# Two-layer transformer on one core: the last heads of each attention taken by TensorE from the copied sums, tokens by halves, and the last attention's keys split during the first one

## What was changed

- For the heads of the last pass or passes (one head for the cross attentions, a pair for the short ones) the sums no longer go through DMAs: TensorE multiplies `acc_out` itself by a small matrix that holds the head's rows of the output weights, once for each of the four partition groups, and ones for the denominator. Layer 1 has no output weights, and a unit matrix stands in their place. VectorE divides and adds the result. The other heads are divided and multiplied during the last pass.
- Layer norm, turning, projection, split and stores go by halves of 512 tokens; the queries' and keys' jobs of the short attentions are interleaved, expert and feed-forward units are ordered by halves, and the result is stored in two pieces.
- The 13 key blocks of cross1 are projected as extra items among the maxima items of cross0's passes 16 to 28, copied by VectorE, and split and stored from GpSimd's side. Their first four stagings are issued after self1's last scores.

The core of the diff:

```diff
-    k_mode = "masked" if a.masked else "aside" if a.keys > 2 * BANK else "plain"
-    k_jobs = [("k", k_mode, c, min(BANK, a.keys - c)) for c in range(0, a.keys, BANK)]
+    k_jobs = [("k", "masked" if a.masked else "plain", c, min(BANK, a.keys - c)) for c in range(0, a.keys, BANK)]
     q_jobs = [("q", "plain", c * BANK, BANK) for c in range(HALVES)]
-    a.jobs = k_jobs + q_jobs
+    if a.masked:
+        a.jobs = k_jobs + q_jobs
+    elif a.cross:
+        a.jobs, a.early_jobs = q_jobs, k_jobs
+    else:
+        a.jobs = [job for pair in zip(k_jobs, q_jobs) for job in pair]
     a.n_k_jobs = len(k_jobs)
     a.v_banks = [(t, min(4, a.key_tiles - t)) for t in range(0, a.key_tiles, 4)]
...
+    a.half_step = 10
+    a.early_from, n = 16, len(a.max_units)
+    early = {(a.early_from + 2 + i) * n + 4: i for i in range(early_jobs)}
+    a.items, a.items_with = [], [0]
+    for v in range(a.n * n):
+        if v in early:
+            a.items.append(("key", early[v]))
+        a.items.append(("max", v))
+        a.items_with.append(len(a.items))
+    a.key_item = {i: k for k, (kind, i) in enumerate(a.items) if kind == "key"}
+    a.job_banks = [i % 3 for i in range(ceil_div(keys, BANK) + HALVES)] if masked else [6, 0]
     return projection_plan(a)
...
+    cross0 = cross_plan("cross0", 6404, masked=True, early_jobs=13)
...
+        early_whole, early_rest = (z[:, b * 4:(b + 1) * 4].rearrange("p t d -> p (t d)") for b in range(2))
+        early_parts = xn[:].rearrange("p t d -> p (t d)")[:, 0:3 * BANK // 2].bitcast(BF16).rearrange(
+            "p (t n) -> p t n", t=3)
...
+            loads.append((late_out["cross0"][32 * g:32 * g + E, 0, 0:D], io["L0_xattn_Wproj"][(H - 1) * E:H * E, :]))
+            head = H - 2 + g // 2
+            loads.append((late_out["self0"][32 * g:32 * g + E, g // 2, 0:D], io["L0_ffn_Wo"][head * E:(head + 1) * E, :]))
...
+                def store_early(i):
+                    _, _, c0, n = cross1.early_jobs[i]
+                    sp.wait_ge(sem("early_split"), i + 1)
+                    sp.dma_start(cross1.k_dram[:, :, c0:c0 + n].rearrange("a p c -> p a c"),
+                                 early_parts[:, :, 0:n]).then_inc(sem("early_stored"), DMA)
...
-                def load_out(first, last):
-                    rows = slice(first * E, last * E)
+                def load_out(half):
+                    rows = slice(0, (H - 2) * E)
                     for kind, dst in enumerate((o_parts, den_parts)):
-                        sp.dma_start(dst[rows], a.o_dram[:, kind, rows].rearrange("g p q -> p g q")
-                                     ).then_inc(sem(a.name + "_out_in"), DMA)
+                        sp.dma_start(dst[rows, half::HALVES], a.o_dram[half::HALVES, kind, rows].rearrange("g p q -> p g q")
...
+                    if 1 <= j < a.n - 1:
                         store_out(j - 1)
-                sp.wait_ge(sem(a.name + "_acc_free"), (a.n - 2) * 4 * DMA)
-                load_out(0, H - 2)
-                store_out(a.n - 1)
-                sp.wait_ge(sem(a.name + "_acc_free"), a.n * 4 * DMA)
-                load_out(H - 2, H)
+                    if a.n - 3 <= j < a.n - 1:
+                        sp.wait_ge(sem(a.name + "_acc_free"), j * 4 * DMA)
+                        load_out(j - (a.n - 3))
             for a in attentions:
-                store_parts(a, 0, a.n_k_jobs)
                 if a is cross0:
...
+                if a is self1:
+                    sp.wait_ge(sem("self1_scores"), 2 * len(self1.all_steps) + self1.n)
+                    sp.wait_ge(sem("early_stored"), cross1.n_k_jobs * DMA)
+                    for j in range(cross1.ring):
+                        stage_keys(cross1, j)
+            result = out.rearrange("a (t p) d -> p (a t) d", p=P)
...
-                    if mode == "aside":
-                        pool.wait_ge(sem("split_part1"), a.jobs_before + i + 1)
-                        if i >= SPLITS:
-                            pool.wait_ge(sem("split_part2"), a.jobs_before + i - SPLITS + 1)
-                            pool.wait_ge(sem("split_part3"), a.jobs_before + i - SPLITS + 1)
-                        nc.gpsimd.tensor_tensor(a.rest[:, b, 0:n], a.whole[:, b, 0:n], a.parts[:, b, 0, 0:n],
-                                                ALU.subtract).then_inc(sem("split_rest"), 1)
...
+                def split_early(i):
+                    n = cross1.early_jobs[i][3]
+                    whole, rest, parts = early_whole[:, 0:n], early_rest[:, 0:n], early_parts[:, :, 0:n]
+                    pool.wait_ge(sem(a.name + "_max_read"), a.key_item[i] + 1)
+                    if i >= 1:
+                        pool.wait_ge(sem("early_stored"), i * DMA)
+                    link(nc.gpsimd.tensor_copy(parts[:, 0, :], whole))
+                    link(nc.gpsimd.tensor_tensor(rest, whole, parts[:, 0, :], ALU.subtract))
+                    link(nc.gpsimd.tensor_copy(parts[:, 1, :], rest))
+                    nc.gpsimd.tensor_tensor(parts[:, 2, :], rest, parts[:, 1, :],
+                                            ALU.subtract).then_inc(sem("early_split"), 1)
...
-                        act.wait_ge(sem("attended"), 2 * attentions.index(a))
                     nc.scalar.activation(acc_out[:], ps[:, ACC_BANK, :],
...
+            def ln_stats(b, src):
+                tiles = range(b * QT, (b + 1) * QT)
+                for t in tiles:
                     last = nc.vector.bn_stats(stats[:, t, :], src[:, t, :])
                 link(last)
-                for t in range(NT):
+                for t in tiles:
                     last = nc.vector.bn_aggr(mean_var[:, t, :], stats[:, t, :])
                 link(last)
-                nc.vector.tensor_scalar(var_eps[:], mean_var[:, :, 1], EPS, None,
-                                        ALU.add).then_inc(sem("ln_variance"), 1)
-                dve.wait_ge(sem("ln_std"), count["ln"])
-                link(nc.vector.reciprocal(rstd[:], std[:]))
-                for t in range(NT):
+                half = slice(b * QT, (b + 1) * QT)
+                nc.vector.tensor_scalar(var_eps[:, half], mean_var[:, half, 1], EPS, None,
+                                        ALU.add).then_inc(sem(f"ln_variance{b}"), 1)
+            def ln_apply(b, dst, src, gain=None, bias=None):
+                count[b] += 1
+                half = slice(b * QT, (b + 1) * QT)
+                dve.wait_ge(sem(f"ln_std{b}"), count[b])
+                link(nc.vector.reciprocal(rstd[:, half], std[:, half]))
+                for t in range(b * QT, (b + 1) * QT):
                     last = nc.vector.tensor_scalar(dst[:, t, :], src[:, t, :], mean_var[:, t, 0:1], rstd[:, t:t + 1],
                                                    ALU.subtract, ALU.mult)
                 if gain is not None:
                     link(last)
-                    link(tt(dst[:], dst[:], W[gain][:].unsqueeze(1).to_broadcast([P, NT, D]), ALU.mult))
-                    last = tt(dst[:], dst[:], W[bias][:].unsqueeze(1).to_broadcast([P, NT, D]), ALU.add)
-                last.then_inc(sem("ln_out"), 1)
-                dve.wait_ge(sem("ln_out"), count["ln"])
-            def turned():
+                    link(tt(dst[:, half], dst[:, half], W[gain][:].unsqueeze(1).to_broadcast([P, QT, D]), ALU.mult))
+                    last = tt(dst[:, half], dst[:, half], W[bias][:].unsqueeze(1).to_broadcast([P, QT, D]), ALU.add)
+                last.then_inc(sem(f"ln_out{b}"), 1)
+                dve.wait_ge(sem(f"ln_out{b}"), count[b])
...
+                def take_key(k, i):
+                    n = cross1.early_jobs[i][3]
+                    dve.wait_ge(sem(a.name + "_max_scores"), k + 1)
+                    if i >= 1:
+                        dve.wait_ge(sem("early_split"), i)
+                    nc.vector.tensor_copy(early_whole[:, 0:n],
+                                          ps[:, A_BANK + 2 * (k % 2), 0:n]).then_inc(sem(a.name + "_max_read"), 1)
                 def join_maxima(j):
...
+                rows = slice(0, (H - 2) * E)
+                o, den = o_parts[rows], den_parts[rows]
                 for half in range(HALVES):
+                    dve.wait_ge(sem(a.name + f"_out_in{half}"), 2 * DMA)
+                    link(tt(den[:, half, :], den[:, half, :], den[:, 2 + half, :], ALU.add))
                     tt(o[:, half, :], o[:, half, :], o[:, 2 + half, :], ALU.add)
-                    summed = tt(den[:, half, :], den[:, half, :], den[:, 2 + half, :], ALU.add)
...
+            def add_late(a, nth, b, bank, dst, done):
+                heads = late_out[a.name].shape[1]
+                per_bank = 2 // heads
+                dve.wait_ge(sem(a.name + "_late"), nth + 1)
+                banks = ps[:, bank:bank + QT // per_bank, 0:2 * (D + 1)]
+                tiles = banks.rearrange("p b (k c) -> p b k c", k=2)
+                rec = late_rec[:].rearrange("p t s e -> p (t s e)")[:, 0:QT * heads].rearrange(
```

(174 more changed lines are left out.)

484 lines of the change are left out of this document (250 added, 234 removed).

## The program it belongs to

```python
# cross0: x attends to ctx with a padding mask; x = attention @ Wproj + bproj
qp = (q @ Wq) * scale; kvp = kv @ Wkv
attn = softmax(where(mask, finfo.min, qp @ k.T)); x = (attn @ v) @ Wproj + bproj
# self0 + experts: z = layer norm; top-2 of 8 experts
xn = layer_norm(x, g1, b1); x = x + softmax(q @ k.T / sqrt(8)) @ v @ Wo
xn2 = layer_norm(x, g2, b2); x = x + sum_e cw_e * (relu(xn2 @ W1_e) @ W2_e)
# self1 (causal), cross1 (to ctx, no mask), feed forward; each followed by a layer norm
x = layer_norm(mha(x, x, causal) + x, g1, be1)
x = layer_norm(x + mha(x, ctx), g2, be2)
x = layer_norm(x + relu(x @ Wf1 + bf1) @ Wf2 + bf2, g3, be3)
# experts with a shared one: softmax router, top 2, silu(x @ gate) * (x @ up), down
```

## The kernel as it stood

| | us |
|---|---|
| median of 3 runs | 2822.0 (2814.44 to 2823.01) |
| profiled execution, its own time | 2820.49 |
| span of its trace | 2818.9 |
| TensorE busy | 2377.8 (84%) |
| VectorE busy | 2337.7 (83%) |
| ScalarE busy | 2154.4 (76%) |
| GpSimd busy | 250.3 (9%) |
| 1792 reductions of maxima in the cross attentions (VectorE) | 1888.8, 1.113 each |
| last `acc_out` copy of cross1 starts | 2704.05 |

### Profiler output for the unedited kernel

The page is one execution under the profiler, slowest core; times in us unless marked ns, Lnnn a source line. Parts: engine busy times, 40 slices in busy tenths (PEclk is TensorE's granted clock), DMA queues, the critical chain, the costliest instruction groups (busy, mean ns, idle before and its releaser), DMA issues.

```text
span 2818.9 us, 58993 instructions
## 1 busy us (share of the span) xinstructions
PE 2377.8 (84%) x23115; PEld 748.0 (27%) x23115; DVE 2337.7 (83%) x2590; ACT 2154.4 (76%) x4095; POOL 250.3 (9%) x684
## 2 busy tenths in 40 slices
PE   3499999999999996498458827999999999999955
PEld 2222222222222221122222213222222222222223
DVE  7599999999999993597446438999999999999825
ACT  3189999999999996299116733999999999999941
POOL 4001101001000001000010040000000100000000
PEclk8699999999999998599669957999999999999987
DMA  4211111111111100210121131111111111111000
GB/s 140 72 31 42 35 50 44 31 40 31 28 41 30 29 19 5 68 40 23 34 68 40 51 107 38 29 41 29 29 41 29 30 41 29 31 40 28 6 5 8
DMA packets 75974, 109.23 MB, mean 39 GB/s; under 512 B 16964, under 2 KB 55672, under 8 KB 75704
## 3 DMA queue, kind: packets, MB, share of 16 engines
q1 hardware_dynamic: 73912, 101.10, 12.4%
q0 software_dynamic: 1792, 4.37, 0.9%
HBM read 73.93 MB, written 22.42 MB: 34 GB/s over the span
## 4 chain that ended last, share of the span: by engine, by line
PE 66%; DVE 18%; ACT 6%; SPq 4%; issue 3%; DMA 3%; POOL 1%; ACTq 0%; POOLq 0%; DVEq 0%
PE ps L1308 65%; DVE maxima L1122 12%; ACT probs L925 4%; ACT probs L881 1%; DVE maxima L1077 1%; SPq L452 1%; DVE scratch L1001 1%; POOL probs L661 1%; SPq L521 1%; DMA o_self<-acc_out 1%; DMA q_stages<-q_cross 1%; PE ps L1316 0%; DVE stats L1006 0%; DVE z L1016 0%; POOL probs L657 0%
## 5 line engine op out<-in xcount | busy, mean ns | idle before, releaser
L1122 DVE TENSOR_REDUCE maxima<-ps 128x1 f32<-128x920 f32 x1792 | 1888.8, 1113 | 102.5 <-PE ps L1308 102.5
L925 ACT ACTIVATE probs<-ps 128x512 f32<-128x512 f32 (+1 forms) x3264 | 1761.2, 594 | 146.6 <-PE ps L1308 146.2
L1308 PE MATMUL ps<-probs,v_stage 128*16 128x256 f32 x14208 | 1158.9, 393 | 0.6 <-ACT acc_out L914 0.4
L1308 PE MATMUL ps<-k_stages,q_stages 64*128 64x460 bf16 (+2 forms) x4032 | 756.3, 373 | 192.2 <-DMA q_stages<-q_cross 68.0
L1308 PE MATMUL ps<-q_stages,k_stages 64*128 64x512 bf16 (+1 forms) x3712 | 725.3, 381 | 46.0 <-ACT probs L881 18.6
L1308 PEld LDWEIGHTS ps<-k_stages,q_stages 64*128 64x128 bf16 x4032 | 193.4, 93 | 1050.0 <-issue 510.2
L1308 PEld LDWEIGHTS ps<-probs,v_stage 128*16 128x16 f32 x14208 | 236.8, 94 | 410.8 <-issue 361.4
L1077 DVE TENSOR_REDUCE maxima<-ps 128x2 f32<-128x1024 f32 (+1 forms) x224 | 240.1, 1108 | 96.1 <-PE ps L1308 92.1
L881 ACT ACTIVATE probs<-ps 128x512 f32<-128x512 f32 x448 | 224.1, 554 | 67.3 <-PE ps L1308 66.2
L1308 PEld LDWEIGHTS ps<-q_stages,k_stages 64*128 64x128 bf16 x3712 | 187.3, 93 | 279.1 <-ACT probs L925 69.8
L1001 DVE TENSOR_TENSOR scratch<-scratch 128x512 f32<-128x512 f32 x14 | 15.2, 1134 | 155.4 <-DMA scratch<-acc_out 91.1
(11 more groups left out here) (211 smaller groups left out, 916.2 us busy)
## 6 DMA issues: line engine op xcount, KB each, us to landing
q_stages<-q_cross SPq DMA_DIRECT2D x256, 48.0 KB, 4.6
k_stages<-k_cross SPq DMA_DIRECT2D x64, 150.2 KB
k_stages<-k_cross SPq DMA_DIRECT2D x64, 150.0 KB
k_cross<-probs SPq DMA_DIRECT2D x24, 384.0 KB, 2.7
scratch<-acc_out SPq DMA_DIRECT2D x512, 16.0 KB
k_stages<-k_cross SPq DMA_DIRECT2D x64, 100.1 KB
k_stages<-k_cross SPq DMA_DIRECT2D x64, 100.0 KB
q_stages<-q_self SPq DMA_DIRECT2D x32, 192.0 KB
```

The lines of the kernel that those rows point to most:

```text
L925: return nc.scalar.activation(probs[0:m, probs_slot(a, j, i), :], ps[0:m, b_bank(a, use), :], ACT.Exp, scale=float(E) ** -0.5)
L1122: nc.vector.tensor_reduce(maxima[:, at, seg:seg + 1], ps[:, A_BANK + 2 * (g % 2):A_BANK + 2 * (g % 2) + 2, 0:a.segment], AX_XY, ALU.max).t ...
L1308: return nc.tensor.matmul(out_, lhsT, rhs, start=start, stop=stop)
```

## Forecast, written ahead of the run

VectorE's maxima were taken to bound the cross attentions, and a serial chain the unsaturated stretches around the change. Removed -120, added +18 and +3, net -99: 2723 us, range 2700 to 2748.

## Measured

Run time went down by 3.2%.

The changed kernel takes 2730.4 us (median of 4 runs, 2728.58 to 2731.16), against 2821.3 us before: a ratio of 0.9681, with a 95% interval from 0.9664 to 0.9698. The kernel is 90.9 us faster. The traces account for 92.2 us (spans 2818.9 and 2726.7 us).

A forecast was written before the change was run, and what follows sets the result against it.

The forecast's parts named there:

- most of the 79.5 us: Between self1's copy and cross1's first product: mostly thirteen key blocks going through TensorE, ScalarE and GpSimd before the norm.
- about 12 for the halves after self0: After self0: 12 us from the halves and from two early expert products, within the -30.
- -22, -30, -43 and -25 us: Time removed after cross0, self0, self1 and from cross1's last copy to the end; sum -120.
- The mechanism: Around the change nothing is saturated; a serial chain counts, from the last copy of the sums to the first score product.
- forecast about 15: After cross0: the late product needs only the copy, so x should be complete about 15 us earlier.
- 7 were forecast for the halves: After cross0: halved norms and stores that begin with the first half's queries give some 7 us more.
- 18 were forecast: After self0: about 18 us from the late heads, within the -30.
- a chain of 36 us: After self1, copy to cross1's first product with keys split and staged beforehand: 36 us instead of 79.5, so -43.
- VectorE's maxima set the pace: Inside the cross attentions VectorE's maxima set the pace; in cross0 VectorE reduces nearly without idle time.
- 1.4 us a key block: In cross0: two banks alternate, so each of thirteen key blocks costs more than its copy, perhaps 1.4 us: +18.
- The feared way to the other side: Passes 16 to 28 wait 8 us or more for GpSimd, early finishing stalls TensorE: 2835 us; slower given 0.02.
- The +3 us for late products: Late products in the short attentions' last passes, GpSimd work and more transfers add 3 us.

## Looking back

### Why the prediction was right, and which terms it missed

In what follows a gap is the time from the start of the last copy of an attention's sums to the first copy of the next attention, or to the end of the kernel.

**Main cause of the measured 91 us.** The last head of each attention no longer goes out through DMA, back, and through a full-width division before the tokens are complete. From the last copy of the sums to complete tokens there were 19.5, 25.4, 31.2 and 17.9 us in the four gaps, 94.0 together, and there are 3.2, 13.0, 7.3 and 2.9, 26.3 together. These 68 us are the largest part of the 109 us by which the gaps shrank; about 5 of them belong to the keys, since with the keys' part alone the count after self1 went from 31.2 to 26.0. Timeline of the kernel before: the store, the division and the product after cross0, then the last addition after self0, self1 and cross1.

```profile
1106.55 5.29 SPq L496 DMA_DIRECT2D scratch<-acc_out  x8
1113.21 4.03 DVE L1001 TENSOR_TENSOR scratch<-scratch 128x512 f32<-128x512 f32 x3 [45.80 <-DMA scratch<-acc_out]
1117.27 3.35 DVE L1156 RECIPROCAL scratch<-scratch 128x512 f32<-128x512 f32 x1
1121.40 2.07 PE L1308 MATMUL ps<-w_o_cross,attT 128*128 128x128 f32 x8 [14.44 <-DVE attT L1001]
...
1370.47 0.69 DVE L1001 TENSOR_TENSOR z<-ps,z 128x512 f32<-128x512 f32 x1 [1.57 <-PE ps L1308]
...
1647.67 0.69 DVE L1001 TENSOR_TENSOR z<-ps,z 128x512 f32<-128x512 f32 x1 [0.16 <-PE ps L1599]
...
2721.22 0.69 DVE L1001 TENSOR_TENSOR z<-ps,z 128x512 f32<-128x512 f32 x1 [0.61 <-PE ps L1599]
```

Until VectorE had the sums back 7.3, 12.0, 10.9 and 7.3 us went by, 37.5 of the 94.0; the rest was division, product and additions. How much of this is shown by a run of its own: with only the store put back ahead of the late product, the gaps grew by 8.5 us after cross0 and by 7.5 after cross1, and by -0.1 after self0. The 5.3 us after self1 came mostly from the key loads, which then stood behind that store; the tokens were complete only 0.8 us later. So 16 us of the 68 are shown by putting back, and the load back and the division were not put back by themselves; that they made up the rest is read from the timelines. The two other parts bound it from the other side: the keys alone were worth 10.7 us and the early turning of the first half 13.0, which leaves about 67 of the 90.9 us for the last heads and for reorderings that were not tested apart.

**The keys' part is worth 10.7 us.** With only the early keys added to the kernel before, the time was 2809.9 us, ratio 0.9963 (0.9951 to 0.9976): 24 us less in the gap after self1, 14 us more in cross0. The forecast said that most of the 79.5 us from self1's last copy to cross1's first product (79.3 by its rows) were the key blocks, and this step was wrong: the thirteen blocks ran beside the last heads' round trip, and only what they stuck out behind it, with the key staging, could be won.

**Turning the first half early is worth about 12 us.** Making TensorE wait for both norms before the first turning cost 13.0 us in the time (one run) and 11.4 us by pieces, with every instruction kept. Projection, split and stores by halves were not undone by that. The forecast had about 12 for the halves after self0, 7 after cross0 and 11 at the end, part of them for other reorderings, which were not tested apart.

**The gaps, term by term.** Forecast were -22, -30, -43 and -25 us, -120 together; measured -19.6, -24.9, -37.0 and -27.7, -109.2 together. The mechanism was right; three sizes were too large and the last 2.7 us too small:

- After cross0 the tokens are complete 16.4 us earlier (forecast about 15), and behind them only 3.2 us were won where 7 were forecast for the halves.
- After self0 the tokens are complete 12.4 us earlier where 18 were forecast. The late product starts 6.5 us after the copy has ended: in TensorE's order it stands behind the other heads' product, which waits for an addition by VectorE. Timeline of the changed kernel:

```profile
1338.91 0.60 ACT L976 ACTIVATE acc_out<-ps 128x512 f32<-128x512 f32 x1 [1.17 <-PE ps L1498]
...
1340.07 2.29 DVE L1315 SCALAR_TENSOR_TENSOR z<-ps,late_rec,z 128x128 f32<-128x128 f32 x8
1342.41 3.79 PE L1498 MATMUL ps<-w_o_self,attT 112*128 112x128 f32 x16 [3.56 <-DVE z L1315]
...
1345.99 3.32 PE L1498 MATMUL ps<-late_self,acc_out 128*128 128x258 f32 x8
```

This is also why the store put back cost nothing in this gap.
- After self1 a chain of 36 us from the copy to the first product was estimated and 42.1 measured. The estimate let the key stagings run ahead at no cost. They were still in the DMA engines when the queries were stored: the last of their packets starts 35.1 us after the copy, and the first product follows 7.1 us later. With one slot ahead instead of four, the chain was 32.0 us and the kernel took 2721.7 us. In the full change, about 9 us of the gain were given back there.
- After cross1 the tokens are complete 15.0 us earlier (forecast 14), and 12.7 us were won behind them (forecast 11).

**The pace of cross0 and the price of a key block.** The forecast held that VectorE's maxima set the pace and charged 1.4 us a key block, the copy of 0.7 us and waiting on top of it, 18 us for thirteen. They cost 13.3 us, 1.05 us in each of twelve passes and 0.6 in the thirteenth. With the key product done twice a pass with a key block grew by 0.90 us, as much as the second product lengthened TensorE's work (0.86 us); with VectorE's copy done twice it grew by 0.52 us, of 0.72 us added. So the step "VectorE sets the pace" was wrong in this form: both engines share the two pairs of banks, TensorE's added time counts in full and VectorE's for the larger part. The feared way to the other side, passes that wait 8 us or more for GpSimd's longer queue, did not come: no pass of cross0 grew by more than 2.9 us.

**The +3 us for late products was too small.** The pieces from first to last copy grew by 21.5 us in the four attentions; less the keys' 13.3 there remain 8.2. Cross0's last pass lasts 28.69 us instead of 25.84: two products of the output weights of 1.16 us each now stand in it, the second (at 1113.11 us) ahead of the last values, and ScalarE's copy came 0.9 us after the sums were ready, behind a table load and a square root that waited for VectorE. Self0's last pass grew by 1.7 us, with late products of 2.01 us in it, the last two of self1 by 1.7 and 1.1, and cross1's last by 1.0. That the forecast for the attentions, 18 and 3 us, comes within half a microsecond of the 21.5 is luck: the error of the key blocks and that of this term cancel.

**The start was not in the sum.** Cross0's first copy comes 4.4 us earlier. By the timelines most of this is one VectorE instruction in the first norm that took 6.91 us beside GpSimd and no longer does; the last section shows it. In all: -109.2 in the gaps, -4.4 at the start, +21.5 in the attentions, -92.1 us; the forecast -99 us and 2723 us (range 2700 to 2748), the time 2730.4 us.

### What to carry to other kernels

When a profile shows all engines idle between stages, count from the last result of one stage to the first work of the next, and ask of every step whether it needs the other results or only waits in the same queue: here one head's trip through DMA held up 1024 tokens. Work that is moved out of a gap is worth only what it sticks out behind the longest chain beside it, so test it alone: the key blocks gave 24 us of the 79 that they seemed to fill, and cost 14 elsewhere. What is issued ahead to save a wait can stand in the way of the stores that end the chain: one slot ahead was 9 us better than four. And when a step is put back to test it, look whether it also moved something else in its queue: the store put back after self1 cost 5.3 us, mostly by delaying the key loads behind it.

### What was not expected of the hardware

In the kernel before, a VectorE instruction on 8 elements per partition took 6.91 us, although it lasts 0.17 us in most other places, and it ended together with a run of fills on GpSimd. Timeline of the kernel before:

```profile
10.65 6.91 DVE L1011 TENSOR_SCALAR var_eps<-mean_var 128x8 f32<-128x8 f32 x1
11.70 0.94 POOL L637 MEMSET ones_row<- 1x1024 bf16 x1
12.59 3.54 POOL L639 MEMSET q_stages<- 128x2048 f32 x2
...
16.09 1.45 POOL L643 MEMSET v_stage<- 128x1632 f32 x1
```

In the changed kernel the two halves of this instruction, at other times and beside other GpSimd work, take 0.85 and 0.25 us:

```profile
9.63 0.85 DVE L1116 TENSOR_SCALAR var_eps<-mean_var 128x4 f32<-128x4 f32 x1
...
11.69 0.25 DVE L1116 TENSOR_SCALAR var_eps<-mean_var 128x4 f32<-128x4 f32 x1
```

The first context product of TensorE then starts at 16.57 us instead of 23.16, and 4.4 of these 6.6 us are left at cross0's first copy. The early turning of the first half has a small part in it: with TensorE waiting for both norms the product starts at 17.50 us and the first copy comes 0.5 us later. The fills run later in the changed kernel, from 18.64 us on, and there another VectorE instruction takes 3.04 us (at 21.71 us) that lasts 0.41 us at 26.08 us.

The Trainium skill, page "SBUF — State Buffer", section "SBUF: two separate sides", says that VectorE and GpSimd share a pair of ports, which the one that starts first holds for its whole instruction. The trace agrees that VectorE ended within 0.02 us of a fill's end (17.56 and 17.54), but it waited through four fills and not through one. In the kernel with only the keys' part, where the norm is whole and the fills stand as before, the instruction takes 6.93 us and the first copy comes at 176.66 us. That this instruction wanted the shared ports is not shown; no run moved the fills alone.
